# RWKV-style block on eight cores: four small row transfers issued one slot later in each group, and two weight loads moved to the change of halves

## The chip, the cores and the metric

One Trainium2 chip, eight cores. Each core runs the same program on one element of the batch of 8, with nothing exchanged between cores. The metric is the device time of one execution in microseconds, that of the slowest core. TensorE (PE) does matrix products, VectorE (DVE) and GpSimd (POOL) elementwise work, ScalarE (ACT) activations; SyncE (SP) does nothing but issue transfers and wait. Some transfers are issued on ACT.

## The reference

For each batch element x is 512 tokens by 512 channels. A first layer norm, a blend of each token with the one before it (five kinds w, k, v, r, g, each with its own small low-rank mix), and projections give a decay w, a key k, a value v, a receptance r and a gate g. With 32 heads of 16 channels each, a recurrence runs over time:

```python
def step(s, inp):
    k_l, v_l, w_l, r_l = inp
    a = k_l[..., :, None] * v_l[..., None, :]
    out = jnp.einsum('bhs,bhst->bht', r_l, faaaa * a + s)
    s_new = a + w_l[..., None] * s
    return (s_new, out)
```

Its output is normalized per head, gated, projected by Wo and added to x. Then a second layer norm and a channel mix follow: `x + sigmoid(xr2 @ fWr.T) * (square(relu(xk2 @ fWk.T)) @ fWv.T)`.

## The kernel before, in words

**Tiling.** Time is cut into two halves of 256 tokens (`b` = 0, 1), and the channels into four groups of 128 (`g` = 0 to 3, eight heads each). The state of a head is 16 by 16, so one group has 16 value columns per key row. They are done in four slots (`i` = 0 to 3) of four columns (`Q = 4`) each. In all that makes 2 x 4 x 4 = 32 slots, numbered n = 16b + 4g + i; s = 4b + g numbers the eight groups. Slots 0 to 15 are the first half, 16 to 31 the second.

**One slot.** SP's transfer at L303 copies value rows from `v_all[b]` (`v_first` for half 0, the tile `xxx` used again for half 1) into one of `BUFS = 6` buffers of the tile `state`: 8 source rows of 4 KB, each repeated 16 times, 512 KB written. DVE multiplies the buffer by the keys (L842, 128x1024) and runs four scans over time (L850, 128x256 each). POOL multiplies by r (step `read`, L999, L1001, L1005). PE sums over the key rows into `ps_y` (step `reduce`, L463), which frees the buffer.

**One group.** Beside its four slots a group has a direct term: DVE's `diagonal` (L858), PE's `head_sums` (L472), DVE's `head_sums` (L864), which multiplies by the group's value rows in `v_rows`, one of two buffers, filled by four transfers of 32 KB at L307; then `sum_y` (L870), and the normalization: `centre` (PE L478, ACT), `variance` (PE L486, ACT L682, POOL L1010), `spread` (PE L494, DVE L876), `gated` (ACT L695, POOL L1020).

**What sets the order.** The order is written out by hand: `schedule()` returns one list of steps, and every engine walks the same list and does the steps it has a part in. So an engine's order follows the list, and only semaphores hold one engine back for another. SP has the steps `slot` and `load`; L303, L307 and L328 share SP's one queue. Before slot n SP waits until `red_done` has reached n - 5 (the buffer is free, from n = 6 on) and, before slots 0 and 16, until all four value projections of the half are there (`v_set`). Before the four `v_rows` transfers of group s it waits until `dv_set` has reached s - 1, which is that L864 of group s - 2 is done. What stands behind a waiting transfer in SP's order waits too.

**The late loads.** Four weights of 1 MB each are loaded by SP inside the list, at L328: load 0 is `W_Wo`, load 1 `W_fWr`, load 2 `W_fWk`, load 3 `W_fWv`. Each waits for the first L842 of all, and loads 2 and 3 also until the small mixing weights that lay in those tiles have been used. In the list load 0 follows slot 10, loads 1 and 2 stand between slots 11 and 12, and load 3 stands between slots 17 and 18. The key product of the channel mix is PE's first use of `W_fWk`, and its value product the first of `W_fWv`.

**Around the change of halves.** PE's list there is: value projections of half 1, key projection of group 4, slots 16 to 19 of DVE, then `head_sums` 3 (which waits for L876 of group 2), `centre` 3 (which waits for L870 of group 3), and then the key projection of group 5 into `ps_k`. ACT's `fade` (L672) then puts the decay beside the keys, and slot 20 of DVE waits for it.

Of the kernel before, what the change touches and what calls it, by code (L numbers as in the profile page):

```python
# [62 lines left out]
def schedule():  # L63
# [22 lines left out]
        ("sum_y", 1), ("read", 0, 2, 1), ("centre", 1), ("reduce", 2, 0), ("slot", 0, 2, 2), ("variance", 1),  # L86
        ("fade", 0, 3), ("load", 0), ("mix", 1, "w", 1), ("slot", 0, 2, 3), ("read", 0, 2, 2), ("load", 1),
        ("mix", 1, "v", 1), ("project", 0, 3, "k"), ("project", 0, 3, "g"), ("read", 0, 2, 3), ("diagonal", 2),
        ("spread", 1), ("load", 2), ("slot", 0, 3, 0), ("decay", 1), ("reduce", 2, 1), ("head_sums", 2), ("gated", 1),
        ("mix", 1, "r", 1), ("project", 1, 0, "v"), ("read", 0, 3, 0), ("mix", 1, "k", 0), ("project", 1, 0, "w"),  # L90
        ("reduce", 2, 2), ("slot", 0, 3, 1), ("project", 1, 1, "w"), ("mix", 1, "k", 1), ("read", 0, 3, 1),
        ("reduce", 2, 3), ("sum_y", 2), ("slot", 0, 3, 2), ("project", 1, 1, "v"), ("diagonal", 3),
        ("project", 1, 2, "v"), ("project", 1, 3, "v"), ("slot", 0, 3, 3), ("project", 1, 0, "k"), ("centre", 2),
        ("slot", 1, 0, 0), ("fade", 1, 0), ("read", 0, 3, 2), ("variance", 2), ("reduce", 3, 0), ("slot", 1, 0, 1),
        ("read", 0, 3, 3), ("project", 1, 2, "w"), ("reduce", 3, 1), ("project", 1, 0, "r"), ("mix", 1, "g", 0),
        ("spread", 2), ("read", 1, 0, 0), ("gated", 2), ("load", 3), ("reduce", 3, 2), ("slot", 1, 0, 2),
        ("reduce", 3, 3), ("project", 1, 1, "r"), ("read", 1, 0, 1), ("head_sums", 3), ("read", 1, 0, 2),
        ("centre", 3), ("fade", 1, 1), ("project", 1, 1, "k"), ("variance", 3), ("reduce", 4, 0), ("mix", 1, "g", 1),
        ("read", 1, 0, 3), ("sum_y", 3), ("slot", 1, 0, 3), ("reduce", 4, 1), ("diagonal", 4), ("slot", 1, 1, 0),
        ("project", 1, 2, "k"), ("spread", 3), ("slot", 1, 1, 1), ("gated", 3), ("slot", 1, 1, 2), ("head_sums", 4),  # L100
        ("reduce", 4, 2), ("read", 1, 1, 0), ("read", 1, 1, 1), ("project", 1, 2, "r"), ("out", 0, (0, 1, 2, 3)),
        ("sum_y", 4), ("reduce", 4, 3), ("fade", 1, 2), ("stats", 2, 0), ("slot", 1, 1, 3), ("slot", 1, 2, 0),
        ("diagonal", 5), ("reduce", 5, 0), ("norm", 2, 0), ("reduce", 5, 1), ("centre", 4), ("project", 1, 0, "g"),
        ("project", 1, 3, "w"), ("read", 1, 1, 2), ("variance", 4), ("read", 1, 1, 3), ("out", 1, (0, 1, 2, 3)),
        ("spread", 4), ("gated", 4), ("turn", 2, 0), ("stats", 2, 1), ("head_sums", 5), ("shift", 2, 0),
        ("slot", 1, 2, 1), ("blend", "fmaa_r", 0), ("sum_y", 5), ("reduce", 5, 2), ("read", 1, 2, 0),
        ("project", 1, 3, "r"), ("norm", 2, 1), ("reduce", 5, 3), ("centre", 5), ("turn", 2, 1), ("variance", 5),
        ("diagonal", 6), ("slot", 1, 2, 2), ("read", 1, 2, 1), ("read", 1, 2, 2), ("slot", 1, 2, 3),
        ("project", 1, 3, "k"), ("blend", "fmaa_k", 0), ("fade", 1, 3), ("project", 1, 1, "g"), ("reduce", 6, 0),
# [28 lines left out]
def wait(eng, sem, value):  # L138

    if value > 0:  # L140
        eng.wait_ge(sem, value)


def build(nc, dram, out):
    with ExitStack() as ctx:
# [110 lines left out]

        gate_bank, out_bank = {}, {}
        order = schedule()
        x_rows = dram["x"].rearrange("(n p) c -> p n c", p=P)
        out_rows = out.rearrange("(n p) c -> p n c", p=P)  # L260
# [23 lines left out]
        def value_parts(n):  # L284

            return [(slice(0, C), n + 1)] if n < ALL - 1 else [(slice(0, C // 2), n + 1), (slice(C // 2, C), n + 2)]
# [4 lines left out]
        @block.sync  # L291
        def _(sp):
            def slot(b, g, i):

                s, n = G * b + g, SLOTS * (G * b + g) + i
                if g == 0 and i == 0:
                    sp.wait_ge(v_set, G * (b + 1))
                if n >= BUFS:
                    sp.wait_ge(red_done, n - BUFS + 1)
                    sp.wait_ge(carry_set, min(n - BUFS + 1, G * SLOTS))  # L300
                runs = v_all[b][32 * i + g:32 * i + 32:G, :, :].rearrange("p q t -> p (q t)")
                repeated = runs.unsqueeze(1).to_broadcast([HG, HEAD, Q * N])
                sp.dma_start(state[:, n % BUFS, 1:1 + Q * N], repeated).then_inc(v_in[n % BUFS], 16)  # L303
                if i == 0:
                    wait(sp, dv_set, s - 1)
                    for q in range(Q):
                        sp.dma_start(v_rows[32 * q:32 * q + 32, s % 2, :], v_all[b][g::G, q, :])\  # L307
                            .then_inc(v_rows_in[s % 2], 16)

            def value(n):  # L310
                for at, done in value_parts(n):
                    if n in VECTOR_SUMS:
                        sp.wait_ge(sum_v_set, done - VECTOR_SUMS[0])
                    else:
                        sp.wait_ge(sum_set, n + 1)
                    sp.dma_start(out_rows[:, n, at], x_all[:, n, at]).then_inc(out_stored, 16)

            def load_mix(n):
                into, kinds = MIX_IN[n]
                sp.dma_start(W[into][:, 0:len(kinds), :], dram[n]).then_inc(mix_in[n], 16)  # L320

            def load(n):

                name = BIG[EARLY + n]
                sp.wait_ge(kv_set, 1)
                if any(name == into for into, _ in MIX_IN.values()):
                    sp.wait_ge(w_low_set, len(KINDS))
                sp.dma_start(W[name][:, :, :], dram[name]).then_inc(big_in[name], 16)  # L328

            sp.dma_start(x_all[:, 0, :], x_rows[:, 0, :]).then_inc(x_in[0], 16)  # L330
            for n in SMALL[1:5]:
                sp.dma_start(small[n][:], dram[n]).then_inc(small_in[n], 16)
            load_mix("mix_rg")
            sp.dma_start(small["later"][:], dram["later"]).then_inc(small_in["later"], 16)
            for t in range(TILES, HALVES * TILES):
                sp.dma_start(x_all[:, t, :], x_rows[:, t, :]).then_inc(x_in[t], 16)
            load_mix("mix_wkv")
            steps = {"load": load, "slot": slot}
            for stage, *at in order:
                if stage in steps:  # L340
                    steps[stage](*at)
            for n in range(ALL):
                value(n)
            sp.wait_ge(out_stored, 16 * (ALL + 1))
# [763 lines left out]
```

## Time and profile before

| what | us |
|---|---|
| median of 3 runs | 255.97 |
| lowest and highest of them | 252.65, 257.78 |
| the profiled execution's own time | 253.64 |
| span of its slowest core (core 4) | 251.8 |
| spans of the eight cores | 246.2 to 251.8 |
| DVE busy | 183.1 (73%) |
| PE busy | 200.1 (79%) |
| POOL busy | 166.0 (66%) |

Times in the trace are microseconds from the first instruction of the core. A span is from the first to the last instruction; the time of an execution is longer, by 1.84 us here. Transfers have a time of issue on SP (the row of the instruction) and land later; a row on DVE says in brackets how long the engine stood idle before it and what ended the wait. Lines such as L842 are lines of the kernel.

### The profile page before, as it was taken

The numbers are of one execution on the slowest core, as the hardware profiler recorded it, in microseconds if no ns is written. First come the engines' busy times: TensorE is split into PE (matmuls) and PEld (weight loads), VectorE is DVE, ScalarE is ACT, GpSimd is POOL, SyncE is SP. The second block draws the span as 40 slices with busy tenths as digits, with TensorE's granted clock in tenths as the row PEclk, the third lists the DMA queues.
The fourth block names the chain that finished last, engine by engine and source line by source line (L and its number), as shares of the span: only waits on it lengthen the run. The fifth ranks groups of instructions, "written<-read, shape, count | busy, mean of one in ns | idle before, by whom it ended". The sixth has DMA issues, their size and how long they took to land. (4 is left out here: it accounts for less than half of the span.)

```text
span 251.8 us, 3196 instructions; the slowest of 8 cores (246.2 to 251.8 us)
## 1 busy us (share of the span) xinstructions
PE 200.1 (79%) x1052; PEld 128.5 (51%) x1052; DVE 183.1 (73%) x304; ACT 79.3 (32%) x198; POOL 166.0 (66%) x169
## 2 busy tenths in 40 slices
PE   6679990996778398987416897879789879999995
PEld 2357870563455186664205444336456654449743
DVE  1648628899999999997479899999988414583013
ACT  2253472123863113223011313266232222333220
POOL 1407995689697999999854897879999841220000
PEclk9799998599799659999965999999999998888887
DMA  5999355555399955228652555555211100010002
GB/s 148 285 325 341 133 130 131 133 160 196 115 167 242 208 170 177 98 57 164 171 152 101 124 120 129 124 134 137 96 47 38 44 0 0 0 41 3 0 0 83
DMA packets 9440, 31.01 MB, mean 123 GB/s; under 512 B 1168, under 2 KB 2832, under 8 KB 8400
## 3 DMA queue, kind: packets, MB, share of 16 engines
q1 hardware_dynamic: 8560, 26.26, 38.5%
q10 hardware_dynamic: 864, 4.56, 5.4%
q8 instruction: 8, 0.13, 0.2%
q14 instruction: 8, 0.07, 0.1%
HBM read 11.94 MB, written 1.05 MB: 52 GB/s over the span
## 5 line engine op out<-in xcount | busy, mean ns | idle before, releaser
L1005 POOL TENSOR_TENSOR state<-state,pr 128x1024 f32<-128x1024 f32 x32 | 71.8, 2242 | 2.6
L842 DVE TENSOR_TENSOR state<-state,ps_k 128x1024 f32<-128x1024 f32 x32 | 38.8, 1212 | 13.6 <-DMA state<-xxx 6.8
L850 DVE TENSOR_TENSOR_SCAN state<-ps_k,carried,state 128x256 f32<-128x256 f32 x64 | 42.8, 732 | 1.7
L850 DVE TENSOR_TENSOR_SCAN state<-ps_k,c_later,state 128x256 f32<-128x256 f32 x64 | 42.8, 732 | 0.6
L463 PE MATMUL ps_y<-state,c_later 128*32 128x256 f32 x256 | 20.8, 410 | 9.5 <-POOL state L1005 7.7
L1010 POOL TENSOR_TENSOR head_rs<-head_var,minus_half 128x16 f32<-128x16 f32 x8 | 23.5, 2936 | 6.5 <-ACT head_var L682 6.5
L360 PE MATMUL ps_a<-mixed_r,W_Wr 128*128 128x256 f32 x64 | 19.0, 448 | 0.2 <-POOL mixed_r L988 0.2
L360 PE MATMUL ps_k<-mixed_k,W_Wk 128*128 128x256 f32 x64 | 18.6, 442 | 0.5 <-issue 0.4
L478 PE MATMUL ps_f<-fin_y,c_later 128*128 128x256 f32 x16 | 6.5, 494 | 15.0 <-DVE fin_y L870 15.0
L360 PE MATMUL ps_a<-channel,W_fWk 128*128 128x128 f32 x128 | 16.3, 292 | 1.7 <-POOL channel L1027 1.7
L360 PEld LDWEIGHTS ps_a<-channel,W_fWk 128*128 128x128 f32 x128 | 16.0, 207 | 3.1 <-issue 3.1
L516 PE MATMUL ps_a<-W_fWr,channel 128*128 128x512 f32 x32 | 16.7, 673 | 0.0
L360 PEld LDWEIGHTS ps_a<-mixed_r,W_Wr 128*128 128x128 f32 x64 | 13.5, 223 | 6.1 <-issue 4.2
L360 PE MATMUL ps_d<-W_fWv,channel 128*128 128x512 f32 (+1 forms) x40 | 16.6, 573 | 0.0
L360 PEld LDWEIGHTS ps_k<-mixed_k,W_Wk 128*128 128x128 f32 x64 | 13.7, 224 | 4.6 <-DVE state L850 1.3
L906 DVE TENSOR_TENSOR rr<-ps_d,rr 128x512 f32<-128x512 f32 (+1 forms) x5 | 2.9, 583 | 18.0 <-PE ps_d L360 17.9
L360 PE MATMUL ps_a<-mixed_g,W_Wg 128*128 128x256 f32 x64 | 15.4, 384 | 0.0
L505 PE MATMUL ps_d<-W_Wo,gate 128*128 128x512 f32 x32 | 15.1, 618 | 0.0
L463 PEld LDWEIGHTS ps_y<-state,c_later 128*32 128x32 f32 x256 | 5.6, 110 | 18.1 <-issue 11.3
L360 PE MATMUL ps_a<-mixed_v,W_Wv 128*128 128x256 f32 x64 | 14.7, 381 | 0.0
L577 ACT ACTIVATE ln<-ps_a,c_first 128x128 f32<-128x128 f32 x28 | 10.6, 457 | 9.0 <-PE ps_a L376 9.0
L360 PEld LDWEIGHTS ps_a<-mixed_g,W_Wg 128*128 128x128 f32 x64 | 12.1, 193 | 2.0 <-ACT pr L661 0.3
(114 smaller groups left out, 331.1 us busy)
## 6 DMA issues: line engine op xcount, KB each, us to landing
state<-v_first SPq DMA_DIRECT2D x16, 512.0 KB
state<-xxx SPq DMA_DIRECT2D x16, 512.0 KB
W_Wv<-in_Wv ACTq DMA_DIRECT2D x1, 1024.0 KB, 12.1
W_Wk<-in_Wk ACTq DMA_DIRECT2D x1, 1024.0 KB, 10.7
W_Wr<-in_Wr ACTq DMA_DIRECT2D x1, 1024.0 KB, 14.7
W_Wg<-in_Wg ACTq DMA_DIRECT2D x1, 1024.0 KB, 18.1
W_Wo<-in_Wo SPq DMA_DIRECT2D x1, 1024.0 KB, 13.1
W_fWr<-in_fWr SPq DMA_DIRECT2D x1, 1024.0 KB, 14.1
```

Of the source, the lines that this page charges most:

```text
L360: last = nc.tensor.matmul(dst, lhs(c), rhs(c), start=(c == 0), stop=(c == G - 1))
L463: last = nc.tensor.matmul(ps_y[32 * q:32 * q + 32, 0:N], sel_r[:, i, :], state[:, n % BUFS, q * N:q * N + N], start=(i == 0), stop=(i == S ...
L478: nc.tensor.matmul(ps_f[:, 0:N], center, fin_y[:, :], start=True, stop=True)\
L505: last = nc.tensor.matmul(out_bank[n][:, :], gate[:, b, c, P * t:P * t + P], W["Wo"][:, c, :], start=(c == 0), stop=(c == G - 1))
L516: last = nc.tensor.matmul(dst[:, :], xr2[:, n % 2, c, :], W["fWr"][:, c, :], start=(c == 0), stop=(c == G - 1))
L577: nc.scalar.activation(ln[k][:, c, 1 + P * n:1 + P * n + P], src[:, P * c:P * c + P], ACT.Identity, bias=vec(f"ln{k}_b", c), scale=vec(f"l ...
L842: nc.vector.tensor_tensor(four, four, ps_k[par][:, 0:N].unsqueeze(1).to_broadcast([P, Q, N]), ALU.mult)\
L850: nc.vector.tensor_tensor_scan(column, ps_k[par][:, N:2 * N], column, (s0, carried)[b][:, g, i, q:q + 1], ALU.mult, ALU.add)\
L906: nc.vector.tensor_tensor(rr[:, n % 2, at], job()[:, at], rr[:, n % 2, at], ALU.mult)\
L1005: nc.gpsimd.tensor_tensor(before, before, pr[:, s % 2, :].unsqueeze(1).to_broadcast([P, Q, N]), ALU.mult).then_inc(rs_set, 1)
L1010: nc.gpsimd.tensor_tensor(head_rs[:, :, :], head_var[:, :, :], minus_half[:, :].rearrange("p (t h) -> p t h", t=TILES), ALU.pow)\
```

## The change

Two edits. In SP's `slot` the condition for the four `v_rows` transfers, with their wait on `dv_set`, is `i == 1` where it was `i == 0`: they are issued behind the slot rows of the group's second slot. In the list, ("load", 2) goes from ahead of slot 12 to ahead of slot 16, and ("load", 3) from ahead of slot 18 to the same place. Every other step keeps its place relative to the others; the rest of the diff is line breaks.

```diff
-        ("spread", 1), ("load", 2), ("slot", 0, 3, 0), ("decay", 1), ("reduce", 2, 1), ("head_sums", 2), ("gated", 1),
+        ("spread", 1), ("slot", 0, 3, 0), ("decay", 1), ("reduce", 2, 1), ("head_sums", 2), ("gated", 1),
...
-        ("slot", 1, 0, 0), ("fade", 1, 0), ("read", 0, 3, 2), ("variance", 2), ("reduce", 3, 0), ("slot", 1, 0, 1),
-        ("read", 0, 3, 3), ("project", 1, 2, "w"), ("reduce", 3, 1), ("project", 1, 0, "r"), ("mix", 1, "g", 0),
-        ("spread", 2), ("read", 1, 0, 0), ("gated", 2), ("load", 3), ("reduce", 3, 2), ("slot", 1, 0, 2),
+        ("load", 2), ("load", 3), ("slot", 1, 0, 0), ("fade", 1, 0), ("read", 0, 3, 2), ("variance", 2),
+        ("reduce", 3, 0), ("slot", 1, 0, 1), ("read", 0, 3, 3), ("project", 1, 2, "w"), ("reduce", 3, 1),
+        ("project", 1, 0, "r"), ("mix", 1, "g", 0), ("spread", 2), ("read", 1, 0, 0), ("gated", 2), ("reduce", 3, 2),
...
                 sp.dma_start(state[:, n % BUFS, 1:1 + Q * N], repeated).then_inc(v_in[n % BUFS], 16)
-                if i == 0:
+                if i == 1:
                     wait(sp, dv_set, s - 1)
                     for q in range(Q):
                         sp.dma_start(v_rows[32 * q:32 * q + 32, s % 2, :], v_all[b][g::G, q, :])\
```

## Rows read from the trace of the kernel before

**Rows 1.** The page: busy tenths in 40 slices of 6.3 us

```profile
PE   6679990996778398987416897879789879999995
...
DVE  1648628899999999997479899999988414583013
...
POOL 1407995689697999999854897879999841220000
```

**Rows 2.** What DVE waited for: us in total, times, longest

```profile
DVE state L842 <- DMA state<-xxx: 6.8, 4, 3.1
DVE state L842 <- DMA state<-v_first: 6.2, 3, 4.4
```

**Rows 3.** DVE in order of time: start, length, line, tiles, [idle before]; slots 16 to 20

```profile
116.36 1.22 DVE L842 TENSOR_TENSOR state<-state,ps_k 128x1024 f32<-128x1024 f32 x1 [1.17 <-DMA state<-xxx]
117.69 2.68 DVE L850 TENSOR_TENSOR_SCAN state<-ps_k,carried,state 128x256 f32<-128x256 f32 x4
123.50 1.22 DVE L842 TENSOR_TENSOR state<-state,ps_k 128x1024 f32<-128x1024 f32 x1 [3.13 <-DMA state<-xxx]
...
127.42 0.46 DVE L876 SCALAR_TENSOR_TENSOR fin_y<-fin_y,half_gn,ps_f 128x256 f32<-128x256 f32 x1
129.57 1.22 DVE L842 TENSOR_TENSOR state<-state,ps_k 128x1024 f32<-128x1024 f32 x1 [1.70 <-DMA state<-xxx]
...
133.98 0.42 DVE L870 TENSOR_TENSOR fin_y<-ps_y,diag 128x256 f32<-128x256 f32 x1
...
139.21 1.22 DVE L842 TENSOR_TENSOR state<-state,ps_k 128x1024 f32<-128x1024 f32 x1 [0.52 <-ACT ps_k L672]
```

**Rows 4.** SP's queue in order of time around the change of halves

```profile
109.81 0.61 SPq L303 DMA_DIRECT2D state<-xxx  x1
110.47 3.22 SPq L307 DMA_DIRECT2D v_rows<-xxx  x4
113.78 0.68 SPq L303 DMA_DIRECT2D state<-xxx  x1
114.56 0.39 SPq L328 DMA_DIRECT2D W_fWv<-in_fWv  x1
```

**Rows 5.** SP's queue, the issue of slot 15 alone

```profile
98.39 0.61 SPq L303 DMA_DIRECT2D state<-v_first  x1
```

**Rows 6.** Windows: PE, PEld, DVE, ACT, POOL busy, PEclk, DMA share, GB/s

```profile
69.00:76.00 7.00, 5.64 (x30) 4.03 (x29) 6.81 (x13) 4.24 (x10) 6.51 (x8) 0.95 0.97 172
...
80.00:87.00 7.00, 1.67 (x12) 0.73 (x11) 6.96 (x12) 0.84 (x2) 5.27 (x6) 0.74 1.02 229
...
98.00:104.00 6.00, 6.00 (x45) 3.73 (x37) 5.93 (x10) 2.98 (x8) 5.71 (x7) 1.00 0.48 191
104.00:110.00 6.00, 5.88 (x27) 4.89 (x28) 5.96 (x11) 1.15 (x3) 5.72 (x9) 1.00 0.01 3
...
128.00:134.00 6.00, 1.19 (x2) 0.49 (x2) 4.23 (x7) 0.69 (x2) 3.48 (x5) 0.50 0.50 160
```

**Rows 7.** DVE in order of time, slots 1 and 2

```profile
42.18 1.22 DVE L842 TENSOR_TENSOR state<-state,ps_k 128x1024 f32<-128x1024 f32 x1 [0.85 <-DMA state<-v_first]
...
47.03 1.22 DVE L842 TENSOR_TENSOR state<-state,ps_k 128x1024 f32<-128x1024 f32 x1 [0.92 <-DMA state<-v_first]
```

**Rows 8.** DMA issues: KB each, median us to landing

```profile
W_fWk<-in_fWk SPq DMA_DIRECT2D x1, 1024.0 KB, 16.5
W_fWv<-in_fWv SPq DMA_DIRECT2D x1, 1024.0 KB, 11.5
```

**Rows 9.** PE in order of time at the end of half 0's last group

```profile
128.02 1.19 PE L472 MATMUL ps_f<-diag,c_later 128*128 128x256 f32 x2 [5.46 <-DVE fin_y L876]
134.46 1.22 PE L478 MATMUL ps_f<-fin_y,c_later 128*128 128x256 f32 x2 [5.25 <-DVE fin_y L870]
135.47 3.15 PE L360 MATMUL ps_k<-mixed_k,W_Wk 128*128 128x256 f32 x8
```

**Rows 10.** What SP's queue waited for

```profile
SPq L307 <- DVE diag L864: 28.9, 4, 13.8
```

More of the change, by code:

```diff
@@ L93, in schedule @@
         ("project", 1, 2, "v"), ("project", 1, 3, "v"), ("slot", 0, 3, 3), ("project", 1, 0, "k"), ("centre", 2),
-        ("slot", 1, 0, 0), ("fade", 1, 0), ("read", 0, 3, 2), ("variance", 2), ("reduce", 3, 0), ("slot", 1, 0, 1),
-        ("read", 0, 3, 3), ("project", 1, 2, "w"), ("reduce", 3, 1), ("project", 1, 0, "r"), ("mix", 1, "g", 0),
-        ("spread", 2), ("read", 1, 0, 0), ("gated", 2), ("load", 3), ("reduce", 3, 2), ("slot", 1, 0, 2),
-        ("reduce", 3, 3), ("project", 1, 1, "r"), ("read", 1, 0, 1), ("head_sums", 3), ("read", 1, 0, 2),
@@ L98, in schedule @@
[L98 to L106, printed above, removed]
+        ("load", 2), ("load", 3), ("slot", 1, 0, 0), ("fade", 1, 0), ("read", 0, 3, 2), ("variance", 2),
@@ new lines, in schedule @@
+        ("reduce", 3, 0), ("slot", 1, 0, 1), ("read", 0, 3, 3), ("project", 1, 2, "w"), ("reduce", 3, 1),
+        ("project", 1, 0, "r"), ("mix", 1, "g", 0), ("spread", 2), ("read", 1, 0, 0), ("gated", 2), ("reduce", 3, 2),
+        ("slot", 1, 0, 2), ("reduce", 3, 3), ("project", 1, 1, "r"), ("read", 1, 0, 1), ("head_sums", 3),
+        ("read", 1, 0, 2), ("centre", 3), ("fade", 1, 1), ("project", 1, 1, "k"), ("variance", 3), ("reduce", 4, 0),
+        ("mix", 1, "g", 1), ("read", 1, 0, 3), ("sum_y", 3), ("slot", 1, 0, 3), ("reduce", 4, 1), ("diagonal", 4),
@@ new lines, in schedule @@
+        ("slot", 1, 1, 0), ("project", 1, 2, "k"), ("spread", 3), ("slot", 1, 1, 1), ("gated", 3), ("slot", 1, 1, 2),
+        ("head_sums", 4), ("reduce", 4, 2), ("read", 1, 1, 0), ("read", 1, 1, 1), ("project", 1, 2, "r"),
+        ("out", 0, (0, 1, 2, 3)), ("sum_y", 4), ("reduce", 4, 3), ("fade", 1, 2), ("stats", 2, 0), ("slot", 1, 1, 3),
+        ("slot", 1, 2, 0), ("diagonal", 5), ("reduce", 5, 0), ("norm", 2, 0), ("reduce", 5, 1), ("centre", 4),
+        ("project", 1, 0, "g"), ("project", 1, 3, "w"), ("read", 1, 1, 2), ("variance", 4), ("read", 1, 1, 3),
@@ L107, in schedule @@
+        ("out", 1, (0, 1, 2, 3)), ("spread", 4), ("gated", 4), ("turn", 2, 0), ("stats", 2, 1), ("head_sums", 5),
+        ("shift", 2, 0), ("slot", 1, 2, 1), ("blend", "fmaa_r", 0), ("sum_y", 5), ("reduce", 5, 2), ("read", 1, 2, 0),
         ("project", 1, 3, "r"), ("norm", 2, 1), ("reduce", 5, 3), ("centre", 5), ("turn", 2, 1), ("variance", 5),
```

## The prediction

> **What bounds the kernel now.** I read the page's slices first [rows 1]. From slice 8 to slice 29 (some 50 to 190 us) DVE stands at 8 or 9 tenths nearly throughout; it falls to 7, 4, 7 in slices 18 to 20, 113 to 132 us. PE is at 9 in the last 45 us, when DVE has little left. So the slots of DVE pace the kernel up to some 197 us, and the channel mix on PE ends it. Time saved on DVE in the first part arrives at the end if nothing else is late by as much.
>
> Next, what DVE waited for [rows 2]. The change touches its two entries for slot rows: 6.8 us for rows of half 1 and 6.2 us for rows of half 0. DVE's order of time shows where the 6.8 us lie [rows 3]: 1.17 ahead of slot 16, 3.13 ahead of slot 17, 1.70 ahead of slot 18, together 6.00; a last 0.8 is ahead of slot 31. A slot costs DVE from 116.36 to 117.69 + 2.68 = 120.37, 4.0 us. Its rows however came at 116.36, 123.50 and 129.57, so 7.14 and 6.07 us apart.
>
> SP's queue shows why [rows 4]. Slot 16 is issued at 109.81, when the last value projection is there. Then come four `v_rows` transfers, 3.22 us of issuing, slot 17 at 113.78, the 1 MB of `W_fWv` at 114.56, and slots 18 to 20 behind it. The load shares the engines with slots 17 and 18. Ahead of all this the transfer engines stand still: after slot 15, issued at 98.39 [rows 5], the windows give a share of 0.48 up to 104 and 0.01 from 104 to 110, at 3 GB/s [rows 6].
>
> **Part 1: load 3 out of the slots' way, the term that counts.** The cost of a row transfer with no weight load beside it is read at the start of half 0: slot 1 is there at 42.18 and slot 2 at 47.03, 4.85 us apart [rows 7], with DVE waiting for both, so these are landings. I take 4.8 us for each of slots 17 and 18 in place of 7.14 and 6.07. Slot 16 stays at 116.36 (part 2). Slot 17 starts at 121.2; DVE is free at 120.4, so 0.8 of wait stays. It is done at 125.2, and L876 adds 0.4. Slot 18's rows land at 126.0, against 125.6, which leaves 0.4 of wait. Gain at slot 18: 129.57 - 126.0 = 3.6 us; I take 3.5. Bounds of this term: not below 0 if slot 17 and 18 keep their old spacing for a reason other than the load; at the top the rows come as fast as DVE uses them, and all wait but slot 16's goes, 3.13 + 1.70 = 4.8 us.
>
> **Part 2: two loads ahead of slot 16, the term that can cost.** SP has nothing between slot 15 (98.39 + 0.61 = 99.0) and slot 16 (109.81), and the conditions of both loads have long been met, so they are issued at about 99.1 and 99.6. What must go through then is the rest of slot 15 and 2 x 1 MB: 0.52 + 2.10 = 2.62 MB from about 100.4. When two loads and slots last ran together the rate was 229 GB/s from 80 to 87 [rows 6]: 2.62 MB / 229 GB/s = 11.4 us, to 111.8. Slot 16's packets, issued at 109.81, start near 111.5 (4.85 ahead of 116.36), so a delay of 0 to 0.3 us, and I take 0. At the poorest rate with a load beside slots, 172 GB/s from 69 to 76 [rows 6], it is 15.2 us, to 115.6, and slot 16 is 4.1 us late. At the best the loads are gone by 110 and nothing is late. I take the 229, since it is the window with two loads queued back to back.
>
> The Trainium skill (DMA: Bandwidth & Descriptors, "Queues, rings and completion order") says that on each DMA engine descriptors are consumed in ring order. By that rule the rows of slot 16 would stand behind the whole of both loads on every engine they use, which speaks against this place for the loads; the row of part 1, in which a load issued behind slot 17 still slowed it, shows that order alone doesn't decide. The rule adds no price of its own here: the rival below has it from rows.
>
> **Part 3: load 2 out of half 0.** `W_fWk` goes from 76 us to 99 us. DVE has no wait for rows between slot 3 and slot 15 (the 6.2 us for half 0 are 4.4 ahead of slot 0 and the waits ahead of slots 1 and 2) [rows 2, 7]. So the relief buys nothing: 0. It isn't missed either: it took 16.5 us to land [rows 8], which from 99.1 is 115.6, and its first user is PE's key product near 181 us, 65 us later; `W_fWv` is used later still. Cover gone: none in reach.
>
> **Part 4: `v_rows` one slot later.** Three effects. (a) Slot 1 no longer has the four small transfers ahead of it, but slot 2 has, and the bytes ahead of slot 2 are the same, so its 47.03 stays and DVE's 0.85 only moves: 0 (bounds: -0.5 to +0.85, the wait itself). (b) Slot 17 is issued at 110.5 and not 113.78. Its rows could start only when slot 16's are through, near 116, so the issue isn't what made it late; the 128 KB move from slot 17 to slot 18, which is inside my 4.8 us. (c) The wait on `dv_set` held SP for 28.9 us in four places, longest 13.8 [rows 10], and then held the second slot of a group behind it; now it holds the third. DVE didn't wait for a single one of slots 21, 25 or 29, so 0. What the move puts at risk: slot 22 now stands behind the wait for L864 of group 3. That ends at 133.9, less the gain; four issues at 0.8 us and the slot give an issue by 137.5 and, with 6.5 us to landing (109.81 to 116.36) [rows 3, 4], rows by 144 at the worst, against a use by DVE at 147.57 less 3.5 = 144.1. That is tight only on paper, since the other two numbers move earlier too; 0, with 0 to 1 us of cost as the bound. `v_rows` itself is used a group later: no cost.
>
> **Does the gain reach the end?** The next to hold DVE is the key projection of group 5. PE stood idle 5.46 and 5.25 us for L876 and L870 [rows 9], both of which come with DVE. It runs `centre` at 134.46, the projection at 135.47 for 3.15 us, and slot 20 starts at 139.21 after a 0.52 wait for ACT [rows 3]. All of it hangs on L870 at 133.98, so it moves by the same 3.5 us. From there to 190 us DVE is again dense [rows 1] and waits for nothing but itself, and PE and POOL there work on what DVE gives them. The tail from 204 us is a fixed sequence on PE. So all of the 3.5 us should arrive.
>
> **Sum.** 3.5 (part 1) + 0 (part 2) + 0 (part 3) + 0 (part 4) = 3.5 us, made against the profiled execution: its span 251.8 becomes 248.3, its own time 253.64 becomes 250.1. That execution lies 2.3 us below the median of the runs shown, 255.97; taken off the median, the forecast is 252.5 us, 1.4% below. A measurement of this kernel can tell about 2%, 5.1 us, from no change.
>
> **The rivals.**
>
> *The loads are still there when slot 16 comes.* Place: the rows of slot 16, behind 2 MB. For it: the 172 GB/s window, and 16.5 us from issue to landing of `W_fWk`, which from 99.6 gives 116.1 [rows 8]. Against it: `W_fWv` alone took 11.5, and half 0's loads had more slots beside them. Price: slot 16 at 116.1 + 4.85 = 121.0, slot 17 at 125.8, slot 18 at 130.6, 1.0 us later than the 129.57 of now: 257.0 us, and up to 258.5 if slot 17 and 18 are slowed too. It turns from gain to loss where the loads leave later than 115.1 (129.57 - 3 x 4.8). Chance 0.14.
>
> *The gain is given back on the way.* POOL stands at 8 or 9 in slices 20 to 30 in places [rows 1], and if it, or PE at the lowered clock, already paced the stretch from 163 us, DVE's early arrival would turn into a wait there. Against it: POOL's work there starts from DVE's. Also here: slots 17 and 18 are slow for a reason of their own at this place. Time 255.5. Chance 0.22.
>
> *All row waits but the first go.* The rows then come at DVE's own pace: 4.8 us from part 1, and the 0.52 ahead of slot 20 if PE's shorter idle time spares it the low clock (0.50 granted from 128 to 134, the 1.2 GHz level, after PE had stood idle [rows 6, 9]; the projection took 3.15 us). 5.3 us, 250.7. For it: the engines have no load beside the slots at all. Against: the 4.85 of rows 7 was without a load too. Chance 0.12.
>
> The forecast has 0.52. Its own range is 1.5 to 4.8 us of gain.
>
> **How the numbers follow.** Forecast 252.5. The range of 8 in 10 takes in the gain of 5.3 with a little of the spread of the runs below (249.5), and above the given-back gain with part of the loads rival (256.8). Faster by over 2%: half of the last rival and the forecast's own edge, 0.14. Slower by over 2% would need 261: 0.04, from the loads rival with a price beyond what the rows give. Within 2%: 0.82.
>
> **What would show each step.** Right: both loads issued near 99; a DMA share near 1 from 101 to about 109 and a gap of less than 2 us ahead of slot 16; slot 16 on DVE within 0.5 us of 116.4, slots 17 and 18 each 4.6 to 5.2 after the one before; no new waits for rows at slots 21 to 29. Wrong: slot 16 waiting over 3 us for rows, or spacings still at 6 to 7 without a load, or rows waited for at slot 22. If slot 20 starts 3 us earlier after slot 15 but the span is the same, the gain was given back and the step "does the gain reach the end" failed.

## The result and the profile after

The changed kernel took 250.18 us in the median of 7 runs (248.69 to 256.41) beside 255.97 us for 7 of the kernel before (252.65 to 257.78). In some executions of either kernel the cores of one die or both show a lower granted clock and take some per cent longer, so the ratio is taken from the others alone: 0.9891, with a 95% interval of 0.9844 to 0.9939. That is 1.1% faster, 2.8 us of 253.64. The forecast was 1.4%, 3.5 us. Both are below the 2% that a measurement of this kernel can tell from no change, and the executions of any of these kernels spread over several per cent on a chip; so what is said of the single parts below rests on stretches inside an execution and not on medians.

The profiled execution took 248.69 us; its slowest core is core 7, with a span of 246.9 us. The page's slices, as in [rows 1]:

```profile
PE   6689993599499768998734987978788969999994
...
DVE  1738737796999999999789899999988710459004
...
POOL 1506894779697799999986697979999845022000
```

DVE's dip at the change of halves, 7, 4, 7 in slices 18 to 20 before, is now 9, 7, 8. What DVE waited for, as in [rows 2]:

```profile
DVE state L842 <- DMA state<-v_first: 6.2, 2, 4.8
...
DVE state L842 <- DMA state<-xxx: 2.8, 4, 1.0
```

6.8 us of waits for half 1's rows have become 2.8; half 0's 6.2 us are as before. DVE in order of time, slots 15 to 20, as in [rows 3]:

```profile
113.58 1.22 DVE L842 TENSOR_TENSOR state<-state,ps_k 128x1024 f32<-128x1024 f32 x1
118.52 1.22 DVE L842 TENSOR_TENSOR state<-state,ps_k 128x1024 f32<-128x1024 f32 x1 [1.01 <-DMA state<-xxx]
122.85 1.22 DVE L842 TENSOR_TENSOR state<-state,ps_k 128x1024 f32<-128x1024 f32 x1 [0.32 <-DMA state<-xxx]
128.01 1.22 DVE L842 TENSOR_TENSOR state<-state,ps_k 128x1024 f32<-128x1024 f32 x1 [0.79 <-DMA state<-xxx]
...
132.76 1.21 DVE L842 TENSOR_TENSOR state<-state,ps_k 128x1024 f32<-128x1024 f32 x1
138.02 1.22 DVE L842 TENSOR_TENSOR state<-state,ps_k 128x1024 f32<-128x1024 f32 x1 [0.90 <-ACT ps_k L672]
```

Slot 17 comes 4.33 us after slot 16 and slot 18 another 5.16 us later, against 7.14 and 6.07 in [rows 3]. SP's queue shows the new order, as in [rows 4, 5]:

```profile
100.71 0.66 SPq L303 DMA_DIRECT2D state<-v_first  x1
101.46 0.51 SPq L328 DMA_DIRECT2D W_fWk<-in_fWk  x1
102.06 0.86 SPq L328 DMA_DIRECT2D W_fWv<-in_fWv  x1
112.12 1.33 SPq L303 DMA_DIRECT2D state<-xxx  x2
113.50 4.66 SPq L307 DMA_DIRECT2D v_rows<-xxx  x4
118.26 5.59 SPq L303 DMA_DIRECT2D state<-xxx  x4
```

Core 7 is here 2.3 us behind the core 4 of before (slot 16 issued at 112.12 and not 109.81). The windows (columns as in [rows 6]) show the empty stretch filled: from 104 to 110 a share of 0.98 at 239 GB/s, where it was 0.01 at 3 GB/s.

```profile
98.00:104.00 6.00, 5.39 (x42) 3.94 (x42) 5.68 (x10) 2.73 (x8) 5.86 (x6) 1.00 0.63 140
104.00:110.00 6.00, 6.00 (x39) 4.25 (x39) 5.96 (x11) 1.35 (x4) 5.71 (x7) 1.00 0.98 239
110.00:112.00 2.00, 1.67 (x8) 1.14 (x7) 1.96 (x4) 0.66 (x2) 2.00 (x3) 1.00 0.89 356
112.00:118.00 6.00, 5.22 (x34) 3.44 (x35) 5.47 (x9) 1.78 (x6) 5.72 (x7) 1.00 0.49 142
128.00:134.00 6.00, 1.15 (x4) 0.93 (x4) 5.77 (x8) 0.04 (x1) 4.89 (x5) 0.70 0.52 150
```

And the landings, as in [rows 8]: 101.46 + 9.7 = 111.2 and 102.06 + 11.6 = 113.7.

```profile
W_fWk<-in_fWk SPq DMA_DIRECT2D x1, 1024.0 KB, 9.7
W_fWv<-in_fWv SPq DMA_DIRECT2D x1, 1024.0 KB, 11.6
```

**Stretches.** The span of the slowest core mixes in what TensorE's clock does in the tail. It fell by 4.9 us, from 251.8 to 246.9, but from the start of slot 31 to the end core 4 took 59.7 us before (granted clock 0.87 from 192 to 251) and core 7 takes 56.0 us now (0.94 from 190 to 246): 3.7 of the 4.9 us lie there. So I compare starts of L842 on DVE, read from the timeline of each core of a profiled execution and averaged over the cores. "16 from issue" is from SP's issue of slot 16 to its start on DVE. Where the granted clock stood below 0.9 from 102 to 116, cores are left out (column n gives how many are in), since PE's projections, and with them the issue of slot 16, come late there.

| kernel | n | 0 to 15 | 16 from issue | 16 to 17 | 17 to 18 | 19 to 20 | 15 to 20 | 20 to 31 |
|---|---|---|---|---|---|---|---|---|
| before | 8 | 73.8 | 6.66 | 6.65 | 5.80 | 5.07 | 27.4 | 53.0 |
| changed | 8 | 73.9 | 6.44 | 4.75 | 4.93 | 4.99 | 24.4 | 52.9 |
| e1 small transfers only | 8 | 73.7 | 6.62 | 5.47 | 6.95 | 5.12 | 27.4 | 53.0 |
| e2 loads only | 8 | 73.7 | 6.68 | 4.37 | 4.28 | 5.20 | 23.8 | 53.1 |
| g3 the same again | 8 | 73.9 | 7.22 | 4.76 | 4.29 | 5.11 | 24.7 | 52.9 |
| g2 changed again | 8 | 73.6 | 6.43 | 4.76 | 4.92 | 4.89 | 24.3 | 53.6 |
| e3 load 3 only | 8 | 75.1 | 9.11 | 4.89 | 4.29 | 5.16 | 25.7 | 53.3 |
| g1 the same again | 8 | 74.7 | 8.93 | 4.75 | 4.29 | 4.97 | 25.3 | 54.7 |
| f1 load 3, new small | 8 | 74.0 | 6.52 | 4.69 | 4.91 | 5.08 | 24.5 | 53.0 |
| e4 both loads early | 6 | 74.3 | 6.45 | 4.86 | 4.81 | 5.10 | 24.4 | 53.0 |
| f2 three loads | 6 | 73.8 | 8.25 | 4.85 | 4.29 | 5.14 | 25.8 | 54.6 |
| f3 loads behind 16 | 8 | 73.8 | 6.74 | 11.19 | 4.29 | 5.28 | 30.8 | 53.2 |
| f4 key early | 2 | 73.6 | 6.67 | 5.10 | 4.29 | 4.28 | 23.6 | 53.4 |
| g4 the same again | 8 | 73.8 | 7.12 | 4.83 | 4.29 | 4.28 | 23.8 | 55.4 |

From slot 0 to slot 31 the change saves 154.2 - 151.2 = 3.0 us, all of it between slots 15 and 20 (27.4 to 24.4).

### The profile page after: what moved, and what is told of

The parts are those of the page before. It is cut to its first block and busy times, and to the rows that moved or that the text cites. A ratio compares the mean times of both kernels' runs of the same rounds, so it can differ in the third digit from the quotient of the medians.

```text
span 246.9 us, 3196 instructions; the slowest of 8 cores (239.6 to 246.9 us)
## 1 busy us (share of the span) xinstructions
PE 200.3 (81%) x1052; PEld 130.0 (53%) x1052; DVE 181.6 (74%) x304; ACT 79.2 (32%) x198; POOL 166.1 (67%) x169
## 5 line engine op out<-in xcount | busy, mean ns | idle before, releaser
L842 DVE TENSOR_TENSOR state<-state,ps_k 128x1024 f32<-128x1024 f32 x32 | 38.8, 1213 | 12.4 <-DMA state<-v_first 6.2
L360 PE MATMUL ps_a<-mixed_g,W_Wg 128*128 128x256 f32 x64 | 19.9, 465 | 0.0
L360 PE MATMUL ps_a<-mixed_r,W_Wr 128*128 128x256 f32 x64 | 19.5, 457 | 0.2 <-POOL mixed_r L988 0.2
L360 PE MATMUL ps_k<-mixed_k,W_Wk 128*128 128x256 f32 x64 | 19.1, 450 | 0.4 <-DVE state L850 0.4
L478 PE MATMUL ps_f<-fin_y,c_later 128*128 128x256 f32 x16 | 6.0, 458 | 15.4 <-DVE fin_y L870 15.4
L360 PEld LDWEIGHTS ps_a<-mixed_g,W_Wg 128*128 128x128 f32 x64 | 15.1, 241 | 3.4 <-ACT pr L661 0.6
L360 PE MATMUL ps_a<-channel,W_fWk 128*128 128x128 f32 x128 | 14.9, 276 | 1.7 <-POOL channel L1027 1.7
L360 PEld LDWEIGHTS ps_a<-channel,W_fWk 128*128 128x128 f32 x128 | 14.5, 192 | 3.1 <-issue 3.1
L463 PEld LDWEIGHTS ps_y<-state,c_later 128*32 128x32 f32 x256 | 5.6, 111 | 18.4 <-issue 11.1
L516 PE MATMUL ps_a<-W_fWr,channel 128*128 128x512 f32 x32 | 14.4, 593 | 0.0
L360 PE MATMUL ps_d<-W_fWv,channel 128*128 128x512 f32 (+1 forms) x40 | 14.2, 507 | 0.0
L360 PEld LDWEIGHTS ps_a<-mixed_v,W_Wv 128*128 128x128 f32 x64 | 11.9, 190 | 1.9 <-ACT e_w L664 0.4
```

The source lines that it names most:

```text
L360: last = nc.tensor.matmul(dst, lhs(c), rhs(c), start=(c == 0), stop=(c == G - 1))
L463: last = nc.tensor.matmul(ps_y[32 * q:32 * q + 32, 0:N], sel_r[:, i, :], state[:, n % BUFS, q * N:q * N + N], start=(i == 0), stop=(i == S ...
L478: nc.tensor.matmul(ps_f[:, 0:N], center, fin_y[:, :], start=True, stop=True)\
L516: last = nc.tensor.matmul(dst[:, :], xr2[:, n % 2, c, :], W["fWr"][:, c, :], start=(c == 0), stop=(c == G - 1))
L842: nc.vector.tensor_tensor(four, four, ps_k[par][:, 0:N].unsqueeze(1).to_broadcast([P, Q, N]), ALU.mult)\
```

## The experiments

**One part alone.** e1 is the kernel before with

```diff
-                if i == 0:
+                if i == 1:
                     wait(sp, dv_set, s - 1)
```

> Only the four small row transfers move behind the second slot; load 3 stays between slots 17 and 18. From the start of slot 15 to the start of slot 20 on DVE the kernel before takes 27.4 us on the mean of the cores, the changed one 24.4. My theory (the load beside slots 17 and 18 was the cost, the small transfers were not): slot 17 comes a little earlier since its rows are issued 3 us ahead of the load, slot 18 as much later; 26.5 to 27.5 us, and a ratio of 0.996 to 1.002. The rival that the 3.2 us in which SP issues the small transfers ahead of slot 17 were the cost: 24.4 to 25, ratio 0.989. If the two parts need each other: 26 and 0.994.

27.4 us, as before. The median of e1, 257.4 beside 257.7 us, says little (6 runs from 256.3 to 264.3). The delay only changed its place, as core 4 shows: slot 17 is 5.26 us after slot 16, slot 18 another 7.84.

```profile
116.48 1.22 DVE L842 TENSOR_TENSOR state<-state,ps_k 128x1024 f32<-128x1024 f32 x1 [1.04 <-DMA state<-xxx]
121.74 1.22 DVE L842 TENSOR_TENSOR state<-state,ps_k 128x1024 f32<-128x1024 f32 x1 [1.25 <-DMA state<-xxx]
129.58 1.22 DVE L842 TENSOR_TENSOR state<-state,ps_k 128x1024 f32<-128x1024 f32 x1 [3.46 <-DMA state<-xxx]
```

Alone this part is worth nothing. e2 is the changed kernel with `i == 0` put back, so only the loads move:

> Only the two loads move ahead of slot 16; the small row transfers stay ahead of slot 17. My theory: the whole gain, 24.4 to 24.8 us from slot 15 to slot 20, slot 17 some 4.8 us after slot 16 and no wait for rows over 1.3 us, ratio 0.988 to 0.992. The rival by which the order of the small transfers is the gain: 27 us and a ratio of 1. If SP's late issue of slot 17 starts to count once the load is gone: slot 17 with 1.5 to 2 us of wait, 25.5 us in all, ratio 0.993.

23.8 us: the whole gain (24.7 in g3, the same kernel again). On core 7 only slot 16 waits for rows; slots 17 and 18 come at DVE's own pace:

```profile
115.39 1.22 DVE L842 TENSOR_TENSOR state<-state,ps_k 128x1024 f32<-128x1024 f32 x1 [0.84 <-DMA state<-xxx]
119.32 1.20 DVE L842 TENSOR_TENSOR state<-state,ps_k 128x1024 f32<-128x1024 f32 x1
123.58 1.22 DVE L842 TENSOR_TENSOR state<-state,ps_k 128x1024 f32<-128x1024 f32 x1
```

Its median, 256.3 beside 257.7 us, says little (5 runs from 250.0 to 258.2).

**Load 3 alone.** e3 keeps load 2 ahead of slot 12 and `i == 0`:

```diff
-        ("spread", 1), ("slot", 0, 3, 0), ("decay", 1), ("reduce", 2, 1), ("head_sums", 2), ("gated", 1),
+        ("spread", 1), ("load", 2), ("slot", 0, 3, 0), ("decay", 1), ("reduce", 2, 1), ("head_sums", 2), ("gated", 1),
...
-        ("load", 2), ("load", 3), ("slot", 1, 0, 0), ...
+        ("load", 3), ("slot", 1, 0, 0), ...
```

> Load 3 alone goes ahead of slot 16; load 2 stays ahead of slot 12 and the small transfers ahead of slot 17. My theory says load 2 was beside slots that DVE did not wait for, and so this gives what both loads give: 24.4 to 24.8 us from slot 15 to slot 20, ratio 0.988 to 0.992. If taking load 2 out of the first half was a part of the gain: the start of slot 15 comes later by as much, and the ratio is 0.993 to 0.997. If two loads ahead of slot 16 cost it some delay in the change, slot 16 comes 0.3 to 1 us sooner after slot 15 here than there (4.95 us there).

The first guess missed: 25.7 us. The second came true in its kind: from slot 0 to slot 15 it takes 75.1 us, 1.1 to 1.4 more than the change and e2. The third missed, and none foresaw that slot 16's rows would take 9.1 us from issue. From slot 0 to slot 31 e3 takes 154.1 us and the kernel before 154.2, so load 3's move alone gains nothing in all. f1 is the same with the small transfers behind the second slot, and g1 is e3 again.

> The changed kernel with load 2 put back ahead of slot 12: load 3 alone ahead of slot 16, the small transfers behind the second slot. The run with load 3 alone and the old place of the small transfers took 25.7 us from slot 15 to slot 20 and 1.2 us more from slot 0 to slot 15. If load 2 ahead of slot 12 is what makes load 3 meet rows of slots 14 to 16: again slot 16 over 6 us after slot 15 on most cores, 25.5 to 26.5 us, slot 0 to slot 15 at 74.5 to 75.5 us. If that was one bad execution or the small transfers' place: 24.4 us and 73.8 us, as in the change.

> The run with load 3 alone ahead of slot 16 and the small transfers ahead of the second slot, once more. In its first execution rows were late from slot 12 on (0 to 1 us of wait at slots 12 and 14, slot 16 8.1 to 10.7 us after its issue where 6.5 is usual), although SP's list up to slot 15 is that of the kernel before. If that is the kernel: slot 16 again over 8 us after its issue on most cores, and load 3 some 15 to 17 us to landing. If it was that execution: slot 16 6.5 to 7 us after its issue and 24 to 24.5 us from slot 15 to slot 20.

g1 repeats e3 (8.9 us from issue, 154.7 us from slot 0 to slot 31), f1 is as good as the change (6.5 us, 24.5 us). So it is the kernel, and with load 2 ahead of slot 12 the place of the small transfers decides it. The trace of core 7 says how. SP's queue and the landings of e3:

```profile
63.23 2.40 SPq L307 DMA_DIRECT2D v_rows<-v_first  x4
65.73 1.63 SPq L303 DMA_DIRECT2D state<-v_first  x2
67.42 1.33 SPq L328 DMA_DIRECT2D W_Wo<-in_Wo  x1
```

```profile
W_Wo<-in_Wo SPq DMA_DIRECT2D x1, 1024.0 KB, 13.7
W_fWr<-in_fWr SPq DMA_DIRECT2D x1, 1024.0 KB, 14.2
W_fWk<-in_fWk SPq DMA_DIRECT2D x1, 1024.0 KB, 16.3
W_fWv<-in_fWv SPq DMA_DIRECT2D x1, 1024.0 KB, 14.7
```

and of f1:

```profile
55.37 7.50 SPq L303 DMA_DIRECT2D state<-v_first  x2
63.76 3.07 SPq L307 DMA_DIRECT2D v_rows<-v_first  x4
67.13 0.68 SPq L303 DMA_DIRECT2D state<-v_first  x1
67.85 0.56 SPq L328 DMA_DIRECT2D W_Wo<-in_Wo  x1
```

```profile
W_Wo<-in_Wo SPq DMA_DIRECT2D x1, 1024.0 KB, 9.7
W_fWr<-in_fWr SPq DMA_DIRECT2D x1, 1024.0 KB, 10.3
W_fWk<-in_fWk SPq DMA_DIRECT2D x1, 1024.0 KB, 12.5
W_fWv<-in_fWv SPq DMA_DIRECT2D x1, 1024.0 KB, 10.8
```

With `i == 0` SP holds slot 9 behind the wait on `dv_set`, then issues slots 9 and 10 and the load in one go, at 65.7 to 67.4. With `i == 1` slot 9 is issued by 62.9 (55.37 + 7.50). The load issued at the same time, 67.4 and 67.9, lands at 81.1 there and at 77.6 here, and each load and row transfer behind it is earlier too. This does not hang on the execution: on the mean of the cores `W_Wo` took 13.0 to 15.2 us to land in each of the nine traces with `i == 0`, and 9.5 to 11.1 in each of the five with `i == 1`.

The landings of the row transfers (a transfer's last semaphore update in the trace) show what this backlog does. In the kernel before the rows of slots 12 to 15 land 0.9, 2.3, 4.5 and 6.2 us ahead of their use on DVE (mean of the cores), so it is harmless, if narrowly. In e3, with load 3 issued right behind slot 15, they land 0.3, 0.4, 0.1 and 0.2 us ahead, and slot 16 is late; in f1 it is 4.1, 5.2, 5.5 and 3.5 us, and in e2, where load 2 is gone from there, 2.9, 3.8, 5.3 and 4.7. One part of e3's loss is not load 3's: on core 0 slot 12 waits 1.04 us, and its rows are there before load 3 is issued.

```profile
99.56 1.22 DVE L842 TENSOR_TENSOR state<-state,ps_k 128x1024 f32<-128x1024 f32 x1 [1.04 <-DMA state<-v_first]
```

```profile
100.35 0.41 SPq L328 DMA_DIRECT2D W_fWv<-in_fWv  x1
```

SP's list up to there is that of the kernel before, where one core waited 0.18 us for slot 12; why six cores in e3 and g1 together, of sixteen, waited 0.27 to 1.04 us is open. From slot 12 to slot 15, behind that wait, e3 takes 14.85 us and the kernel before 14.09.

**Both loads early.** e4 has `("load", 2), ("load", 3)` ahead of slot 12, small transfers as in the change.

> Both loads stand ahead of slot 12, the small transfers as in the change. It asks whether the idle stretch ahead of slot 16 is what pays, or only that no load stands beside slots 17 and 18. My theory: the latter; slots 12 to 15 have rows in store and hide 1 MB more, so 24.3 to 24.6 us from slot 15 to slot 20 and slot 15 no later than 112, ratio 0.988 to 0.993. The rival (the idle stretch pays): slots 12 to 14 wait for rows, 2 to 5 us together, and slot 15 comes later by as much; ratio 0.997 to 1.01.

24.4 us, slot 0 to 15 0.4 us longer, ratio 0.9845 with an interval of 0.9739 to 0.9951, too wide to tell it from the change. The idle stretch is not what pays; what pays is that no load stands beside slots 16 to 18.

**More of the load.** f2 has `("load", 1)` too ahead of slot 16, with `i == 0`; f3 has the two loads directly behind slot 16 instead, with `i == 0`:

```diff
-        ("load", 2), ("load", 3), ("slot", 1, 0, 0), ...
+        ("slot", 1, 0, 0), ("load", 2), ("load", 3), ...
```

> Three loads (W_fWr too) ahead of slot 16, the small transfers at their old place; set against the run with two loads there (23.8 us from slot 15 to slot 20, slot 16 5.2 us after slot 15). The idle stretch is some 6 to 8 us long. If rows stand behind whatever is left of the loads: the third MB pushes slot 16 by 2 to 4.5 us, so 26 to 28 us and a ratio near 1.000. If transfers of a queue share the engines rather than stand in order: slot 16 under 1 us later and slots 17 and 18 at 5 to 6 us, 25 to 26 us in all.

> Both loads directly behind slot 16 (ahead of slot 17), the small transfers ahead of them: 2 MB beside slots 16 to 18 with the idle stretch left empty. My theory of the cost (1 MB beside them cost 7.14 + 6.07 - 2 x 4.3 = 4.6 us on one core and 3.6 on the mean): two cost 6 to 9 us over the 23.8 of loads ahead of slot 16, so 30 to 33 us from slot 15 to slot 20, and a ratio to the kernel before of 1.01 to 1.025. If the cost is one of order at SP and not of bytes: as in the kernel before, 27.4 us and 1.00.

f2: 8.25 us from issue against 6.7 and 7.2 with two loads, 25.8 us in all. The third MB costs slot 16 some 1.3 us, which lies between the two guesses (2 to 4.5, and under 1), and with 54.6 us from slot 20 to slot 31 nothing is left of the gain (154.1 us from slot 0 to slot 31). Core 4 of f2, slots 16 to 18:

```profile
118.36 1.22 DVE L842 TENSOR_TENSOR state<-state,ps_k 128x1024 f32<-128x1024 f32 x1 [2.90 <-DMA state<-xxx]
123.38 1.22 DVE L842 TENSOR_TENSOR state<-state,ps_k 128x1024 f32<-128x1024 f32 x1 [1.02 <-DMA state<-xxx]
127.67 1.21 DVE L842 TENSOR_TENSOR state<-state,ps_k 128x1024 f32<-128x1024 f32 x1
```

f3: 30.8 us, 7.0 over e2, as forecast from bytes. Its median, 256.7 beside 256.9 us, does not show it (4 runs from 255.6 to 259.5, beside 7 from 252.0 to 262.6). All of it stands ahead of slot 17, whose rows are issued behind the loads, on core 4 of f3 7.79 us of wait; slot 18's rows come in time.

```profile
116.25 1.22 DVE L842 TENSOR_TENSOR state<-state,ps_k 128x1024 f32<-128x1024 f32 x1 [1.13 <-DMA state<-xxx]
128.05 1.22 DVE L842 TENSOR_TENSOR state<-state,ps_k 128x1024 f32<-128x1024 f32 x1 [7.79 <-DMA state<-xxx]
132.34 1.22 DVE L842 TENSOR_TENSOR state<-state,ps_k 128x1024 f32<-128x1024 f32 x1
```

**A version that might be better.** f4 is e2 with the key projection of group 5 and its fade moved ahead:

```diff
-        ... ("project", 1, 1, "r"), ("read", 1, 0, 1), ("head_sums", 3),
+        ... ("project", 1, 1, "r"), ("project", 1, 1, "k"), ("fade", 1, 1), ("read", 1, 0, 1), ("head_sums", 3),
...
-        ... ("centre", 3), ("fade", 1, 1), ("project", 1, 1, "k"), ("variance", 3), ...
+        ... ("centre", 3), ("variance", 3), ...
```

> The two loads ahead of slot 16, the small transfers at their old place, and on top the key projection of group 5 with its fade ahead of head_sums 3, where PE stands idle. The wait of slot 20 for ACT (0.5 to 1 us) should go: 22.9 to 23.3 us from slot 15 to slot 20 against 23.8, if the rows of slot 20 are there; ratio to the kernel before 0.983 to 0.989. If the rows are then what slot 20 waits for: 23.5 us, and no gain over two loads alone.

Only two of its cores can be read. So it ran again as g4, beside the changed kernel (g2) and e2 (g3), on one chip:

> The changed kernel itself on this chip, as the measure for the next two. 24.4 us from slot 15 to slot 20 on undisturbed cores, ratio to the kernel before 0.985 to 0.994.

> The two loads alone, with the small transfers at their old place. If these transfers behind the second slot cost 0.5 us, as the first execution of each says: 23.8 us from slot 15 to slot 20 against 24.4, no wait for rows ahead of slot 18, and a time 0 to 1 us below the changed kernel's. If the difference was chance: 24.4 us here too.

> The two loads, the old place of the small transfers, and the key projection of group 5 ahead of head_sums 3, once more, since six of the eight cores of its first execution ran at a lowered TensorE clock. On undisturbed cores: slot 20 4.28 us after slot 19, 23.0 to 23.6 us from slot 15 to slot 20, and from slot 20 to slot 31 53.0 to 53.4 (0.2 us given back at L876 of group 4, which then waits for PE). Time 0.3 to 1.5 us below the two loads alone if nothing else gives way; the same if it is given back.

Medians were 260.1 us before, 256.4 for g2, 254.7 for g3 and 251.1 for g4 (246.6 to 263.2); g4's ratio is 0.986 with an interval of 0.9714 to 1.0006, so unclear. Inside, slot 20 does come 4.28 us after slot 19, and it is given back at once. Core 7 of g4:

```profile
134.07 1.22 DVE L842 TENSOR_TENSOR state<-state,ps_k 128x1024 f32<-128x1024 f32 x1
139.04 0.48 DVE L876 SCALAR_TENSOR_TENSOR fin_y<-fin_y,half_gn,ps_f 128x256 f32<-128x256 f32 x1 [0.98 <-PE ps_f L494]
140.00 1.22 DVE L842 TENSOR_TENSOR state<-state,ps_k 128x1024 f32<-128x1024 f32 x1 [0.48 <-DMA state<-xxx]
```

DVE now waits 0.98 us for PE ahead of L876, and 0.48 us for rows ahead of slot 21. On this core slot 20 to slot 31 takes 54.5 us and in g3 52.8; the two waits are 1.5 of these 1.7 us. On the mean of the cores it is 55.4 against 52.9. Over this stretch the granted clock was 0.89 to 0.97 on the cores of g4 and 1.00 on seven of the eight of g3; in f2 and g1, without the early key projection, most cores had 0.91 to 0.97 there too and were longer (54.6 and 54.7 us). So part of the difference goes with the clock, and whether the edit lowers it isn't shown. I don't hold g4 for better than the change.

Between g2 and g3 the profile doesn't decide either. From slot 15 to 20 the change has 24.36 and 24.28 us, the loads alone 23.79 and 24.65. They differ in where the wait is: with `i == 1` slot 16 is there 6.4 us after its issue in both executions but slot 18 waits 0.6 us more (4.92 against 4.29); with `i == 0` slot 18 never waits, and slot 16 takes 6.7 to 7.2.

## Why the prediction was right, and where it was not

**Part 1, the load beside slots 17 and 18: right.** e2 has the whole gain, e1 none, and f3 makes it larger with more bytes. Said 4.8 us per slot, measured 4.75 and 4.93 on the mean of the cores. The size of the term: said 3.5 us, measured 3.1 from slot 15 to slot 20. I read it on core 4, where slots 17 and 18 took 13.2 us behind slot 16 in all; the mean over the cores was 12.45 us (6.65 + 5.80), and on core 5 it was 10.5. So the term for these two slots is 12.45 - 9.68 = 2.8 us on the mean and 13.2 - 9.9 = 3.3 on core 4; the rest of the 3.1 is slot 16, 0.2 us sooner after slot 15, and slot 20, 0.1 sooner after slot 19. That load 3's move is enough by itself, as the sum had it, did not hold: part 3.

**Part 2, no delay for slot 16: right.** 6.44 us from issue where it was 6.66. Said both loads through by 111.8, which is 114.1 in core 7's time; the later one landed at 113.7. By the Trainium skill (DMA: Bandwidth & Descriptors, "Queues, rings and completion order") each DMA engine consumes its descriptors in ring order, so that rows issued behind a load stand behind it on the engines they share. In f3 slot 17, issued behind both loads, waits 7.8 us on core 4, and in f2 the third load moves slot 16 by 1.3 us: there the traces agree. The order of issue isn't the whole account here: in the kernel before, slot 17 was issued ahead of load 3 and was late all the same [rows 3, 4], and in e3 the rows of slots 14 and 15, issued ahead of load 3, landed 4 and 6 us closer to their use.

**Part 3, load 2 out of half 0 is worth nothing: right only beside the moved small transfers.** This is the step that failed, without harm to the sum. f1 against the change: 24.5 and 24.4. With the small transfers at their old place load 2's move is worth 0.8 to 1.4 us from slot 0 to 15 and 0.7 to 2 us from 15 to 20 (e3 and g1 against e2 and g3). So load 3's move pays only with one of the two others, whichever it is. I had asked whether DVE waited for slots 12 to 15 in the kernel before, and not how far ahead of their use the rows landed: 0.9 us at slot 12.

**Part 4: the sum right, two steps of it wrong.** (a) held: slots 0 to 3 take the same. (b) said that the 128 KB behind slot 17 lie inside the 4.8 us; slot 18 takes 4.92 us, nearly that, but with the loads alone it takes 4.29, DVE's own pace, so the move costs it 0.6 us. (c) said that SP's wait on `dv_set` costs nothing since DVE waits for no slot behind it. The wait is down from 28.9 to 11.0 us in the trace, and what it did was to bunch the rows of slots 9 and 10 with load 0, which made the loads of half 0 longer in landing (by some 4 us in e3 against f1). That is hidden before, and it is what e3 pays for. That the two misses cancel is luck: with both loads moved, the two places of the small transfers can't be told apart from slot 15 to slot 20. The sum gave no weight to slot 21 either, whose rows no longer stand behind the wait: they land 4.5 us ahead of their use in the change and 0.9 in e2, and in g1 six cores wait 0.25 to 0.82 us for them. That no row wait appears at slots 21 to 29 of the change held; slot 22's rows, the risk that was named, land 1.6 us ahead.

**Does the gain reach the end: right.** 20 to 31 takes 53.0 and 52.9 us; in g2, the changed kernel again, 53.6, since two cores took 55.4 and 55.5 us at a granted clock of 0.83. From slot 31 to the end six of the eight cores took 52.9 to 56.1 us before and all eight take 52.9 to 56.0 now, so the tail gives nothing back. Slot 20 hangs on the key projection as before, and on core 7 a wait of 0.90 us for ACT remains. The projection ran at a lowered clock in both traces, 0.60 granted on core 4 before and 0.53 on core 7 now, so part of it at the 1.2 GHz level, after PE had waited for L870 (5.25 us [rows 9] and 4.86 us). The windows of its run, before and then changed (columns as in [rows 6]):

```profile
135.47:138.62 3.15, 3.15 (x12) 2.56 (x10) 3.05 (x6) 0.66 (x2) 0.80 (x1) 0.60 0.23 81
```

```profile
133.91:137.43 3.52, 3.52 (x12) 2.82 (x10) 3.11 (x6) 0.66 (x2) 0.79 (x1) 0.53 0.51 169
```

**The rivals.** The loads that are still there when slot 16 comes did not happen in the change; they did in e3 and in f2. The gain given back did not happen either, but the 0.8 us that g4 has at slot 20 was given back. Rows at DVE's own pace came true at slots 17 and 18 on some cores of e2.

## What to carry to other kernels

A bulk load in the same queue as latency-bound transfers costs where the consumer has no store: the same 1 MB beside slots 12 to 15 or ahead of slot 16 was free while the rows landed some us ahead of their use (in e3 they didn't, and it wasn't), and beside slots 17 and 18 it cost 3 us. Look for the stretch in which the queue stands still for a semaphore, and count what must be through when it wakes. A wait in an issuing queue that no consumer feels still shapes the traffic, because it bunches what stands behind it. Ask of hidden transfers how far ahead of their use they land, and not only whether anyone waits: a part worth nothing alone can be what makes the other part safe.

## What was not expected of the hardware

The same 512 KB row transfers ran at very different speeds at the same share of busy DMA engines. With a share near 0.5 it was 191 GB/s from 98 to 104 in the kernel before [rows 6], and in the changed kernel, core 7, it was 125 from 116 to 118 at a share of 0.52, with both loads landed. On some cores of e2 slots 17 and 18 came without a wait, and on others slot 17 came up to 1.3 us later, in the same execution. I have no experiment on what sets the speed; it stays open.

Issuing the four small transfers took SP 2.4 us in places and 4.66 us in the changed kernel at 113.5.
